# A decoder layer on one core: the turn of the row maxima moves behind the next score products, and an unused product is left out

### What is the reference?

```python
x = _layernorm(x + _L0_attn_ref(x, ...))          # retention: (q k^T / sqrt(8) * decay) v, normed, gated, projected
x = _layernorm(x + _L0_xattn_ref(x, ctx, ctx, ...))  # softmax(q k^T / sqrt(8)) v, projected
x = _layernorm(x + _L0_ffn_ref(x, ...))           # causal softmax attention, layernorm, then:
    topv, topi = jax.lax.top_k(softmax(h @ wg), 2)
    h1 = gelu(h @ w1 + bb1); y = h1 @ w2 + bb2    # of the two chosen experts, weighted
```

### What does the change do?

The turn of the maxima becomes a function of its own. It is called in slot k = 1 behind the score products, where it stood at the end of slot k = 0 before, and the unused product `pe_keep_clock(bankB, 1)`, whose result nobody reads, is left out of it. The waits are the same three.

```diff
+    def pe_turn_maxima(g):
+        m = softmaxed(g)
+        pe.wait_ge(*(f_Vl(g + 1) if begun(g + 1) else f_r(g - 3)))
+        pe.wait_ge(*f_mTs(m - 1))
+        pe.wait_ge(*f_max(GT * m + GT - 1))
+        for t in range(GT):
+            i = pe.matmul(bankB[0:32, t * P:(t + 1) * P], mx[m % 2][:, t, :], ident16[:, :], start=True, stop=True)
+        i.then_inc(f_mT.of(m), 1)
...
     def pe_second(g, k):
-        if k == 0 and begun(g - 2) and kind(g - 2) != "ret":
-            m = softmaxed(g - 2)
-            pe.wait_ge(*(f_Vl(g - 1) if begun(g - 1) else f_r(g - 5)))
-            pe.wait_ge(*f_mTs(m - 1))
-            pe_keep_clock(bankB, 1)
-            pe.wait_ge(*f_max(GT * m + GT - 1))
-            for t in range(GT):
-                i = pe.matmul(bankB[0:32, t * P:(t + 1) * P], mx[m % 2][:, t, :], ident16[:, :], start=True, stop=True)
-            i.then_inc(f_mT.of(m), 1)
...
         if NG * GT <= s - LS < TILES:
             pe_scores(s - LS)
+        if k == 1 and begun(g - 2) and kind(g - 2) != "ret":
+            pe_turn_maxima(g - 2)
         if begun(g) and not first_later(s):
             pe_first(g, k)
```

### What did one profiled run look like?

The page is one execution under the profiler, slowest core; times in us unless marked ns, Lnnn a source line. Parts: engine busy times, 40 slices in busy tenths (PEclk is TensorE's granted clock), DMA queues, the critical chain, the costliest instruction groups (busy, mean ns, idle before and its releaser), DMA issues.

```text
span 1242.2 us, 46286 instructions
## 1 busy us (share of the span) xinstructions
PE 1039.6 (84%) x17773; PEld 763.7 (61%) x17773; DVE 845.1 (68%) x2338; ACT 845.5 (68%) x1884; POOL 905.7 (73%) x859
## 2 busy tenths in 40 slices
PE   5888888888989999999999998878687799999562
PEld 2555555554555555555555556577686799999341
DVE  4677677765788778777787789544443466676585
ACT  2445555668899988888888886345454577777376
POOL 3788888856666666888888878756655766677596
PEclk9999899976999999999999989668987999999876
DMA  5565332211223322333322223122221235552463
GB/s 158 132 178 159 93 84 76 68 44 48 72 83 86 85 83 83 95 98 92 96 85 84 83 72 89 50 57 63 61 63 54 78 101 150 146 142 59 144 179 93
DMA packets 142935, 116.90 MB, mean 94 GB/s; under 512 B 20075, under 2 KB 131180, under 8 KB 142684
## 3 DMA queue, kind: packets, MB, share of 16 engines
q1 hardware_dynamic: 131996, 92.36, 27.1%
q0 software_dynamic: 8416, 17.38, 4.3%
q10 hardware_dynamic: 2304, 4.20, 0.9%
HBM read 45.64 MB, written 30.95 MB: 62 GB/s over the span
## 4 chain that ended last, share of the span: by engine, by line
PE 49%; ACT 19%; issue 12%; POOL 8%; DVE 7%; DMA 2%; another core or an unknown queue 2%; SPq 1%; ACTq 0%; DVEq 0%; POOLq 0%
PE bank L1241 10%; PE bank L1232 10%; ACT Kz L696 6%; PE bank L556 3%; PE bank L621 3%; PE bank L559 3%; PE bank L452 3%; ACT xs L746 3%; PE bank L496 2%; DVE P L860 2%; ACT P L740 2%; PE bank L519 2%; PE bank L526 2%; PE bank L459 2%; POOL Plo L785 2%
## 5 line engine op out<-in xcount | busy, mean ns | idle before, releaser
L785 POOL TENSOR_TENSOR Plo<-P 128x1024 f16<-128x1024 f32 x192 | 364.1, 1897 | 116.4 <-ACT P L740 83.5
L1285 POOL DMA_INDIRECT expert_rows<-yo,ix x135 | 171.1, 1267 | 103.6 <-DVE ix L1279 61.0
L1256 ACT ACTIVATE G<-bank,we 128x128 f32<-128x128 f32 x540 | 154.5, 371 | 77.9 <-PE bank L1232 47.5
L1241 PE MATMUL bank<-we,G 128*128 128x128 f32 x1080 | 155.9, 290 | 24.0 <-ACT G L1256 15.6
L836 DVE TENSOR_REDUCE mx<-bank 128x16 f16<-128x1024 f32 x128 | 156.6, 1224 | 26.8 <-PE bank L474 26.1
L696 ACT ACTIVATE Kz<-kh,col 128x512 f16<-128x512 f16 x256 | 167.2, 718 | 0.1
L802 POOL DMA_INDIRECT block_rows<-xs,slots x128 | 131.8, 1030 | 39.9 <-issue 34.2
L1232 PE MATMUL bank<-hTb,we 128*128 128x128 f32 x1080 | 153.1, 288 | 6.4 <-issue 4.2
L1241 PEld LDWEIGHTS bank<-we,G 128*128 128x128 f32 x1080 | 140.8, 203 | 27.9 <-ACT G L1256 17.5
L519 PE MATMUL bank<-Vh,P 64*128 64x17 f16 (+1 forms) x3072 | 145.3, 170 | 8.7 <-issue 8.6
L519 PEld LDWEIGHTS bank<-Vh,P 64*128 64x128 bf16 x3072 | 124.4, 94 | 44.0 <-issue 30.2
(11 more groups left out here) (185 smaller groups left out, 2213.0 us busy)
## 6 DMA issues: line engine op xcount, KB each, us to landing
Qz<-qh SPq DMA_DIRECT2D x192, 64.0 KB
Kst<-kh SPq DMA_DIRECT2D x192, 64.0 KB
xrow<-block_rows SPq DMA_DIRECT2D x135, 65.0 KB
y_t<-expert_rows SPq DMA_DIRECT2D x16, 512.0 KB, 4.2
Qz<-ql SPq DMA_DIRECT2D x96, 64.0 KB
Kst<-kl SPq DMA_DIRECT2D x96, 64.0 KB
xT<-xt SPq DMA_DIRECT2D x16, 256.0 KB, 2.8
xs<-x SPq DMA_DIRECT2D x16, 256.0 KB
```

The costliest lines, as they stand in the source:

```text
L785: pool.tensor_tensor(Plo[n % 3][:, :], P32[n % 3][:, :], upper(n), ALU.subtract).then_inc(f_Pl.of(n), 1)
L1241: i = pe.matmul(bank[:, 4 + p, 0:P], G[b][:, c, :], we[b][:, W2 + c * P:W2 + (c + 1) * P], start=c == 0, stop=c == FC - 1)
L1256: i = act.activation(G[b][:, c, :], bank[:, 2 + p, c * P:(c + 1) * P], ACT.Gelu_apprx_tanh, bias=we[b][:, B1 + c:B1 + c + 1])
L1285: pool.indirect_dma_start(ydst[:, :], bass.IndirectOffsetOnAxis(ix2[s % DEEP][:, :], 0), yo[s % DEEP][:, :], None).then_inc(b_sc.of(s), 16)
```

### How long did it take before?

| | |
|---|---|
| time, median of 3 (lowest to highest) | 1240.79 us (1232.07 to 1241.42) |
| the profiled execution: its time, its span | 1243.54 us, 1242.2 us |
| mean granted TensorE clock | 0.914 |
| busy: TensorE, VectorE, ScalarE, GpSimd | 84%, 68%, 68%, 73% |
| chain that ended last: PE, ACT, issue, POOL, DVE | 49%, 19%, 12%, 8%, 7% |
| busy TensorE, 280 to 450, 450 to 620, 620 to 780 us | 152.01 of 170, 158.18 of 170, 146.37 of 160 us |
| granted clock in these three stretches | 0.92, 0.98, 0.97 |

### Did it help?

Run time went up by 2.7%.

The changed kernel takes 1271.07 us (median of 10 runs, 1260.13 to 1278.82), the kernel before 1237.43 us in its 10 runs: a ratio of 1.0266, with a 95% interval of 1.0226 to 1.0305. It is slower by some 33 us, outside the predicted range. The execution that was profiled is one of the quickest of the changed kernel, 1256.67 us, so its trace shows less of the loss than a usual run does.

A forecast was written before the change was run, and what follows sets the result against it. It took TensorE to bound about 280 to 780 us, handing over to ScalarE and VectorE within groups. A gain of 5 to 6 us, against at most 1 us for the order, led to 1236 us, range 1225 to 1245.

The forecast's parts named there:

- Where the wait stands: End of slot k = 0: most of the unused product's 1.12 us lies in the shadow of the wait for the last row maximum.
- What the shadow is worth: TensorE, 280 to 780 us: a product taken off counts only where nothing else holds the next one; at most 36 us.
- in this group nothing is gained: Group where the maximum ends at 643.40 us and the product at 643.44: the next scores would wait for the same maximum.
- the sum: 32 softmax groups at 0.25 us, 8 us, about two thirds on the path setting the end; at most 1 us charged for order.
- a gain of 5 to 6 us: Softmax groups where the product outlasts the maximum: 0.2 to 0.3 us mean, 8 us in all, two thirds of it counting.
- the rival: Copy and transfer wait on the turn in every group, idling lowers the clock: 19 us more, 1260 us; slower by over 1%, chance 0.1.
- The order: Slot k = 1: scores start 0.33 us earlier, turn and ScalarE's copy of the maxima some 0.4 us later; at most 1 us charged.

### Why was the prediction wrong?

**The main cause.** Taking the unused product out left TensorE idle for 1.3 us on average in 30 of the 32 softmax groups, 38.5 us in all, while it waits for the last row maximum, and its granted clock fell: from 0.94 to 0.87 between 280 and 800 us. The idle time by itself cost nothing measurable, the lowered clock did: nine groups with a clock of 1.00 in both profiles take 145.16 us before and 144.80 us after, gaps included, and fourteen whose clock fell from 1.00 take 24.8 us more. The kernel before with the product alone taken out, the turn in its old place, took 1267.41 us; the changed kernel with the product alone put back took 1238.11 us, against 1238.57 us for the kernel before. So the product is worth the whole loss of some 33 us within the intervals, and the new place of the turn nothing that can be measured (ratio 0.9966 to 1.0034).

**Where the wait stands: right.** The prediction said that most of the product lies in the shadow of a wait that stays, in time that TensorE would otherwise spend waiting for the maximum. It does: in the changed kernel one such maximum ends at 377.05 us and the mask product ahead of the scores begins at 377.19, after 1.31 us of idle time.

**What the shadow is worth: the step that failed.** From "in this group nothing is gained" the prediction concluded that taking the product out costs nothing either: the sum had no term for the clock, though the product kept TensorE busy during the wait. In its place the runs showed a fall of the granted clock from 0.94 to 0.87 between 280 and 800 us and a loss of some 33 us. To nothing for the clock the sum added a gain of 5 to 6 us from groups in which the product outlasts the maximum, 0.16 to 0.19 us in each of 32; the nine groups at full clock show 0.04 us each. The fall of the clock entered only as part of the rival, with a chance of 0.1. It should have been the main case: the product's result is read by nobody and its name is `pe_keep_clock`, and the profile before shows a clock of 0.98 from 450 to 620 us while TensorE's products waited hardly at all for the maxima.

**How the low clock costs time.** In the changed kernel a pair of groups, from turn to turn, took 32.40 us at a granted clock of 1.00 (32.20 us before), and the next pair, with as many products, 35.90 us at 0.86. A likely reason, argued here and not shown, is that TensorE doesn't set every group's end and that a slower product fills some of a wait that was there.

**The order: small, as predicted.** The prediction charged at most 1 us for the later turn, because ScalarE's own queue usually holds the copy of the maxima longer. The copy does wait for the turn more often (11 times and 5.9 us in the changed kernel, 3 times and 3.2 us before), but with the product put back it waited 12 times and 6.9 us and the time was that of the kernel before, within 4 us. So 1 us can be neither confirmed nor excluded. The rival that the prediction named, 0.6 us in each of 32 groups and 1260 us in all, joined a late copy with a lowered clock; the late copy was worth nothing that can be measured, and the clock alone brought more than the rival's 19 us.

**A dose, and a control.** With half a product (128x256) put into each of these gaps the idle time was 15.6 instead of 38.5 us, the clock 0.909 and the time 1246.54 us. With the same 32 products placed where TensorE had work anyway, ahead of the output projection, the gap stayed (33.0 us in all), the clock was 0.879 and the time 1290.4 us. So in these runs the clock hung on the wait being filled; the loss through the clock, rather than the bare idle time, rests on the nine groups with the gap that take no longer at full clock, and on the same 128x512 product that takes 2.07 us in the changed kernel and 1.13 us in the same group of the kernel before.

What stays open is why the clock falls after some gaps and not after others: at the same gaps it was 1.00 in one pair of groups and 0.86 in the next. The length of the gap doesn't decide it: behind a gap of 1.39 us the clock of the next group was 0.81 (492 to 510 us), and behind another of 1.39 us it was 1.00 (697 to 714 us).

### What carries over to other kernels?

An unused product in the shadow of a wait is not free to remove: ask first what the granted clock does in that stretch, and count what TensorE did ahead of the wait without it. Here a filler cost nothing measurable where it ended with the wait it filled, and 19 us where TensorE had other work; so its place matters, and not only that there is one. When a change drops work and moves work at once, take the two apart before blaming the move.

### What was not expected of the hardware?

With idle times of 1.3 us, once in some 16 us, the granted clock fell on a TensorE that the profile shows busy for 82% of the span: to 0.83 from 280 to 540 us and 0.92 from 540 to 800 us, where it was 0.94 and 0.95. The Trainium skill's page "TensorE: Matmul & The Clock Gate", section "What's actually happening", calls the throttled state the default that activity releases; the traces agree so far that filling this wait brought the clock from 280 to 800 us back to 0.95. The clock wasn't kept by the number of products: with all 17773 TensorE instructions, but the gap open, the stretch stood at 0.87.
